# All of attention's matmuls on 64-row halves of the array, with two banks used crosswise

## The diff under test

Every matmul of P times V and of the fill work is split into two of 64 rows, as the scores are already. While the upper half of the array adds to one bank, the lower half adds to the other; in a second step the halves trade banks. P times V is done for two units at once, step 0 after the score of an odd unit and step 1 after the next score; the last two units still use 128 rows. Fill work takes banks 6 and 7 together (Q with K, two tiles of V, the two halves of an output row), and each accumulation has two phases with a semaphore between them. Six P buffers replace four. The pieces of fill work are spread by an estimate of each unit's slack, and stand ahead of P times V where a group begins. The bound goes by DMA: the norms' maxima of all partitions are stored to memory and loaded into every partition, VectorE takes their maxima there, and GpSimd computes the root and the factor. Left out of the diff: V and the output projection, which use `halves` as Q and K do, the new semaphores, the memory layout, and VectorE's and GpSimd's side of the same order.

```diff
 def fill_of(c):
 
+
+    def both(kind, *key):
+        return [(kind,) + key + (ph, i) for ph in range(2) for i in range(4)]
+
+    if c < ND - 1:
+        order = [both("qk", c + 1, si) for si in range(NB)]
+        if c < 4:
+            order = [order[0], both("v", 4 * c)] + order[1:]
+        early = [p for o in order for p in o]
+        late = both("v", 4 * c + 2) if c < 4 else []
+        placed = [(0.78 * (i + 1) / len(early), p) for i, p in enumerate(early)]
+        placed.append((0.82, ("nrm", c + 1)))
+        placed += [(0.84 + 0.15 * (i + 1) / len(late), p) for i, p in enumerate(late)]
+        return placed
...
 def attention_walk():
 
+
+
+
+
     due = {}
+    exp_us = {512: 1.115, 384: 0.904, 256: 0.689, 128: 0.45}
     for c in range(ND):
         lo = c * PER_PAIR
-        cost = [0.2 + 0.00167 * UNITS[u][4] for u in range(lo, lo + PER_PAIR)]
-        total = sum(cost)
+        weight = []
+        for u in range(lo, lo + PER_PAIR):
+            slack = exp_us[UNITS[u][4]] - 0.65 * UNITS[u][4] / 512
+            begins = u % 2 == 1 and u >= 3 and (u - 3) in GROUP_BEGIN
+            ends = u % 2 == 0 and u >= 4 and (u - 3) in GROUP_END
+            weight.append(slack + (0.6 if begins or ends else 0.0))
+        total = sum(weight)
         todo = fill_of(c)
         done = 0.0
         for i in range(PER_PAIR):
             u = lo + i
-            done += cost[i]
+            done += weight[i]
             yield ("score", u)
             if u >= 1 and is_diag(u - 1):
                 yield ("mask", u - 1)
-            if u >= 3:
-                yield ("av", u - 3)
+            now = []
+            while todo and todo[0][0] <= done / total + 1e-9:
+                if now and todo[0][1][-2:] == (1, 0) and now[-1][-2:] == (0, 3):
+                    break
+                now.append(todo.pop(0)[1])
+            begins = u % 2 == 1 and u >= 3 and (u - 3) in GROUP_BEGIN
+            if begins:
+                yield from now
+            if u % 2 == 1 and u >= 3:
+                yield ("av", u - 3, 0)
+            if u % 2 == 0 and u >= 4:
+                yield ("av", u - 4, 1)
                 if u - 3 in GROUP_END:
                     g = GROUP_END[u - 3]
                     yield ("fin", g)
@@ -111,11 +116,15 @@
                     due.setdefault(u + 11, []).append(("scale", g))
             for ev in due.pop(u, []):
                 yield ev
-            while todo and todo[0][0] <= done / total + 1e-9:
-                yield todo.pop(0)[1]
-    yield ("mask", NU - 1) if is_diag(NU - 1) else ("none",)
-    for u in range(NU - 3, NU):
-        yield ("av", u)
+            if not begins:
+                yield from now
+            if ("nrm", c + 1) in now:
+                due.setdefault(u + 1, []).append(("bst", c + 1))
+                due.setdefault(u + 3, []).append(("bld", c + 1))
+                due.setdefault(u + 5, []).append(("bmx", c + 1))
+        yield from (p for _, p in todo)
+    yield ("av", NU - 4, 1)
+    yield ("avf", NU - 2)
     yield ("fin", GROUP_END[NU - 1])
...
+        def halves(c, key, ph, i, ready, done, parts):
+
+            if ph == 0 and i == 0:
+                claim(6)
+                claim(7)
+                for w in ready:
+                    pe.wait_ge(*w)
+            if ph == 1 and i == 0:
+                n["fh"] += 1
+                pe.wait_ge(m_fh, n["fh"])
+            for kc in (2 * i, 2 * i + 1):
+                for k in range(2):
+                    u = (k + ph) % 2
+                    r = slice(64 * k, 64 * k + 64)
+                    lhs, rhs = parts(u, kc)
+                    m = pe.matmul(bank(6 + u), lhs[r, :], rhs[r, :],
+                                  start=(ph == 0 and kc == 0), stop=(ph == 1 and kc == ND - 1),
+                                  skip_group_check=True)
+                    if ph == 1 and kc == ND - 1:
+                        m.then_inc(done, 1)
+            if ph == 0 and i == 3:
+                m.then_inc(m_fh, 1)
+
+        def qk_halves(c, si, ph, i):
+            halves(c, si, ph, i, [(m_wqk[c % 3], 16 * (c // 3 + 1))], m_qp,
+                   lambda u, kc: (wqk_at(c, "qk"[u])[:, 128 * kc:128 * (kc + 1)], xt(si, kc, 0, 512)))
+            if ph == 1 and i == 3:
+                n["qk"] += 2
+                bank_free[6] = (m_qe, n["qk"] - 8 - 1)
+                bank_free[7] = (m_qe, n["qk"] - 8)
+
...
+        def norms(c):
+
+            for k in range(2):
+                b = 6 + k
+                claim(b)
+                pe.wait_ge(m_sq, 8 * c + 7 + k)
+                for si in range(NB):
+                    m = pe.matmul(bank(b)[32 * si:32 * (si + 1), :], ONES[:, 0:32],
+                                  s_q2[:, 2048 * k + 512 * si:2048 * k + 512 * (si + 1)],
+                                  start=True, stop=True, tile_position=(0, 32 * si),
+                                  skip_group_check=True)
+                m.then_inc(m_np, 1)
+                bank_free[b] = (m_nx, 2 * c + k + 1)
...
+                v0, step = ev[1:]
+                swap = (v0 // 2 + step) % 2
+                g = 4 * UNITS[v0][0] + UNITS[v0][1]
+                if step == 0:
+                    pe.wait_ge(m_ex, v0 + 2)
+                    if is_diag(v0 + 1):
+                        pe.wait_ge(m_mk, DIAG_NO[v0 + 1])
+                    if v0 in GROUP_BEGIN:
+                        pe.wait_ge(m_ve, VE0 if g < 16 else 2 * VE0)
+                        claim(4)
+                        claim(5)
+                        if g > 0:
+                            pe.wait_ge(m_oc, 2 * g)
+                else:
+                    pe.wait_ge(m_ah, v0 // 2 + 1)
+                for u in (v0, v0 + 1):
+                    c, b, kt, off, w = UNITS[u]
+                    for k in range(2):
+                        i = (k + swap) % 2
+                        r = slice(64 * k, 64 * k + 64)
+                        m = pe.matmul(bank(4 + i)[:, off:512], v_at(kt, c)[r, 64 * i:64 * i + 128],
+                                      p_at(u)[r, 512 * i:512 * i + w],
+                                      start=(step == 0 and u in GROUP_BEGIN),
+                                      stop=(step == 1 and u in GROUP_END), skip_group_check=True)
+                    if step == 1:
+                        m.then_inc(m_av, 1)
+                if step == 0:
+                    m.then_inc(m_ah, 1)
+            elif ev[0] == "avf":
+                pe.wait_ge(m_ex, ev[1] + 2)
+                pe.wait_ge(m_av, ev[1])
+                for u in (ev[1], ev[1] + 1):
+                    c, b, kt, off, w = UNITS[u]
+                    for i in range(2):
+                        m = pe.matmul(bank(4 + i)[:, off:512], v_at(kt, c)[:, 64 * i:64 * i + 128],
+                                      p_at(u)[:, 512 * i:512 * i + w], start=False,
+                                      stop=(u in GROUP_END), skip_group_check=True)
+                    m.then_inc(m_av, 1)
...
     def p_at(u):
-        return s_p[:, 1024 * (u % 4):1024 * (u % 4 + 1)]
+        return s_p[:, 1024 * (u % 6):1024 * (u % 6 + 1)]
...
                 act.wait_ge(m_sc, u + 1)
-                if u >= 4:
-                    act.wait_ge(m_av, u - 3)
+                if u >= 6:
+                    act.wait_ge(m_av, u - 5)
...
-        def norm_max(w, c):
-            i = 2 * c + (w == "k")
-            v.wait_ge(m_np, i + 1)
-            col = 4 * (c % 2) + 2 * (w == "k")
-            v.reduce_max(qkmb[:, col:col + 1], bank(fb()), axis=AX.X).then_inc(m_nx, 1)
+        def norm_max(c):
+            for k in range(2):
+                v.wait_ge(m_np, 2 * c + k + 1)
+                if k == 0 and c >= 2:
+                    v.wait_ge(m_ns, 16 * (c - 1))
+                v.reduce_max(qkm[:, 2 * (c % 2) + k:2 * (c % 2) + k + 1], bank(6 + k),
+                             axis=AX.X).then_inc(m_nx, 1)
 
         def bound_max(c):
-            v.wait_ge(m_tp, c + 1)
-            v.reduce_max(Bw[:, 2 * c:2 * c + 2],
-                         bank(fb())[0:1, 0:256].rearrange("p (i n) -> p i n", i=2),
+            v.wait_ge(m_nl, 16 * (c + 1))
+            if c >= 2:
+                v.wait_ge(m_nb, c - 1)
+            v.reduce_max(bmx[:, 4 * (c % 2):4 * (c % 2) + 2], s_bb[:].rearrange("p (n w) -> p w n", w=2),
                          axis=AX.X).then_inc(m_tx, 1)
 
-        def bound_out(c):
-            v.wait_ge(m_bp, c + 1)
-            v.tensor_copy(nB[:, c:c + 1], bank(fb())[:, 0:1]).then_inc(m_nb, 1)
...
+        def bound(c):
+
+            b = bmx[:, 4 * (c % 2):4 * (c % 2) + 4]
+            g.wait_ge(m_tx, c + 1)
+            step(g.tensor_tensor(b[:, 2:3], b[:, 0:1], b[:, 1:2], ALU.mult))
+            step(g.tensor_tensor(b[:, 3:4], b[:, 2:3], half, ALU.pow))
+            g.tensor_scalar(nB[:, c:c + 1], b[:, 3:4], -QSCALE, None, ALU.mult).then_inc(m_nb, 1)
 
...
+        def norms_store(c):
+            sp.wait_ge(m_nx, 2 * c + 2)
+            sp.dma_start(dBnd[c],
```

(164 more changed lines are left out.)

47 lines of the change are left out of this document (15 added, 32 removed).

## The program it belongs to

```python
def attn(x):                       # b=8, s=2048, d=1024, 16 heads of 64
    q, k, v = (split_heads(x @ W + b) for W, b in ((Wq, bq), (Wk, bk), (Wv, bv)))
    scores = einsum('bhqd,bhkd->bhqk', q, k) / sqrt(64)
    p = softmax(where(causal, scores, -inf))
    return merge_heads(einsum('bhqk,bhkd->bhqd', p, v)) @ Wo + bo

def ffn(x):                        # weights are int32 times 1/127
    return (silu(x @ wg.T) * (x @ wu.T)) @ wd.T

x = x + layernorm(attn(layernorm(x)))
x = x + layernorm(ffn(layernorm(x)))
```

## Baseline

| What | us |
|---|---|
| median of 3 runs | 1178.18 (1175.69 to 1179.07) |
| profiled execution, its time | 1177.35 |
| profiled execution, span of its slowest core | 1175.8 (cores 1164.8 to 1175.8) |
| TensorE (PE) busy in the span | 1029.4 (88%) |
| ScalarE (ACT) busy in the span | 461.9 (39%) |
| first exponential of attention begins | 113.56 |
| last exponential of attention begins | 583.12 |
| a DMA of the reciprocals to 64 partitions, issue to landing | 2.9 |
| shortest idle of ScalarE between two exponentials that follow one another | 0.18 |
| exponential of a unit with 512, 384, 256, 128 queries | 1.11, 0.90, 0.69, 0.47 |

### One profiled run, no edit

How to read it: one execution, slowest core, us unless ns; L and a number is a source line. 1 busy time by engine, 2 the same in 40 slices (tenths; PEclk the granted TensorE clock), 3 DMA queues, 4 the chain that set the end, 5 groups by cost and what they waited for, 6 DMA issues and landing times.

```text
span 1175.8 us, 16071 instructions; the slowest of 8 cores (1164.8 to 1175.8 us)
## 1 busy us (share of the span) xinstructions
PE 1029.4 (88%) x4952; PEld 415.6 (35%) x4952; DVE 433.1 (37%) x793; ACT 461.9 (39%) x522; POOL 196.2 (17%) x354
## 2 busy tenths in 40 slices
PE   0677989889898988887965899999999999999997
PEld 0333323232222222221332444444444444444443
DVE  1343445353534443442775851212121212222222
ACT  0544766665666868676522352111111111010111
POOL 3224202121111211110323321000000000011011
PEclk9988999999999999998988999999999999999999
DMA  7440311101012201103147437333333231023331
GB/s 166 126 126 13 60 28 30 28 20 38 20 38 55 38 20 37 29 11 100 46 134 167 156 97 165 62 54 54 56 67 66 46 54 19 22 104 108 108 108 54
DMA packets 36209, 80.26 MB, mean 68 GB/s; under 512 B 12896, under 2 KB 13024, under 8 KB 35872
## 3 DMA queue, kind: packets, MB, share of 16 engines
q0 software_dynamic: 9424, 27.27, 14.2%
q1 hardware_dynamic: 25984, 50.74, 13.3%
q10 hardware_dynamic: 720, 1.22, 0.3%
HBM read 89.43 MB, written 17.04 MB: 91 GB/s over the span
## 4 chain that ended last, share of the span: by engine, by line
PE 70%; DVE 9%; DMA 9%; issue 5%; ACT 5%; POOL 1%; SPq 1%; ACTq 0%; DVEq 0%; POOLq 0%
PE ps L641 14%; PE ps L624 14%; PE ps L617 13%; PE ps L558 8%; PE ps L439 7%; PE ps L539 5%; PE ps L427 4%; ACT s_p L702 3%; DMA s_xs<-x 3%; DVE s_oab L846 3%; PE ps L595 2%; DMA s_bo<-bor 2%; DVE s_q L860 2%; DMA den<-s_oab 1%; DMA s_r<-inv 1%
## 5 line engine op out<-in xcount | busy, mean ns | idle before, releaser
L702 ACT ACTIVATE s_p<-ps,s_small 128x1024 bf16<-128x1024 f32 (+1 forms) x320 | 308.1, 987 | 156.4 <-PE ps L539 151.8
L558 PE MATMUL ps<-s_p,s_v 128*128 128x512 bf16 (+3 forms) x640 | 182.4, 360 | 44.6 <-DVE s_oab L846 44.3
L624 PE MATMUL ps<-s_xt,s_gu 128*128 128x512 bf16 x768 | 183.0, 381 | 6.4 <-DVE s_h L896 6.4
L617 PE MATMUL ps<-s_xt,s_gu 128*128 128x512 bf16 x768 | 181.4, 379 | 0.0
L641 PE MATMUL ps<-s_wd,s_h 128*128 128x512 bf16 x768 | 165.9, 379 | 0.0
L896 DVE TENSOR_TENSOR s_h<-s_stg,ps 128x512 bf16<-128x512 bf16 x96 | 66.0, 688 | 247.3 <-PE ps L624 247.3
L723 ACT ACTIVATE s_stg<-ps 128x512 bf16<-128x512 f32 x96 | 57.3, 597 | 242.0 <-PE ps L617 242.0
L439 PE MATMUL ps<-s_xt,s_wqk 128*128 128x512 bf16 x512 | 144.3, 387 | 1.5 <-ACT s_xt L672 1.5
L539 PE MATMUL ps<-s_q,s_k 64*128 64x512 bf16 (+3 forms) x640 | 117.7, 363 | 8.3 <-ACT s_p L702 6.6
L624 PEld LDWEIGHTS ps<-s_xt,s_gu 128*128 128x128 bf16 x768 | 75.2, 98 | 98.6 <-issue 9.4
L641 PEld LDWEIGHTS ps<-s_wd,s_h 128*128 128x128 bf16 x768 | 75.1, 98 | 90.6
(11 more groups left out here) (63 smaller groups left out, 675.7 us busy)
## 6 DMA issues: line engine op xcount, KB each, us to landing
s_xs<-x SPq DMA_DIRECT2D x48, 512.0 KB, 4.2
s_gu<-wgu POOLq DMA_DIRECT2D x24, 512.0 KB, 5.9
s_r<-inv SPq DMA_DIRECT2D x64, 128.0 KB, 2.9
x<-s_xs SPq DMA_DIRECT2D x16, 512.0 KB, 2.9
y<-s_xs SPq DMA_DIRECT2D x16, 512.0 KB, 2.9
s_wd<-wd POOLq DMA_DIRECT2D x24, 256.0 KB, 6.6
s_wqk<-wqk POOLq DMA_DIRECT2D x8, 512.0 KB, 7.1
s_wv<-wv POOLq DMA_DIRECT2D x2, 1024.0 KB, 14.0
```

Of the source, the lines that this page charges most:

```text
L558: m = pe.matmul(bank(4 + i)[:, off:512], v_at(kt, c)[:, 64 * i:64 * i + 128], p_at(u)[:, 512 * i:512 * i + w], start=(u in GROUP_BEGIN), s ...
L617: m = pe.matmul(bank(bg), s_gu[:, 2048 * (hc % 4) + 128 * kc: 2048 * (hc % 4) + 128 * (kc + 1)], xt(si, kc, 0, 512), start=(kc == 0), stop ...
L624: m = pe.matmul(bank(bg + 1), s_gu[:, 2048 * (hc % 4) + 1024 + 128 * kc: 2048 * (hc % 4) + 1024 + 128 * (kc + 1)], xt(si, kc, 0, 512), sta ...
L702: act.activation(dst, src, AF.Exp, bias=nB[:, c:c + 1], scale=QSCALE).then_inc(m_ex, 1)
```

## Timing with the edit

Slower: a run takes 5.7% more time than it did.

The kernel became slower: 1245.74 us against 1177.68 us, ratio 1.057 (95% interval 1.054 to 1.061). Both times are medians of four executions; ratios compare only executions that a slower state of one die did not disturb, so where the two disagree the ratio is the number to take.

A forecast was written before the change was run, and what follows sets the result against it. TensorE was taken to set the pace in attention, with ScalarE the next limit. 42 + 10 - 8 - 4 - 3 = 37 us off 1178 gave 1141 us, 8 times in 10 between 1105 and 1177.

The forecast's parts named there:

- The bound by DMA: At the first bound: two DMAs of about 3 us were to cost about 4 us.
- half matmuls in pairs stream at the full rate: On TensorE: half-array pairs should stream at the old rate, since weight loads on the two halves overlap.
- The strongest counter-case: On TensorE: if a half's load cannot hide, each pair takes 0.31 instead of 0.21 us, the kernel about 1215 us.
- The term for weight loads: At switches between 128-row and 64-row work: 0.1 us uncovered twice a unit, 64 us over 320 units, counted as 42.
- two thirds: Share of the 64 us counted, because in pairs with little fill work ScalarE's floor of about 337 us comes first.
- 0.18 of handover: Between ScalarE's exponentials: about 0.18 us each, 305 times, on top of their 282 us, as a floor.
- The gain before P times V: Fill work ahead of a group's first P times V recovers about 10 of 43 us spent on banks 4 and 5.
- Banks 6 and 7 taken together: In fill work: waiting for two evictions costs roughly 8 us in all.
- 42 + 10 - 8 - 3: Terms in us: weight loads 42, banks 4 and 5 10, banks 6 and 7 minus 8, semaphores between steps minus 3.

The follow-up runs named there:

- constant bound: The bound replaced by -16 for all pairs, leaving out its work: ratio 0.983 in the kernel after, 0.993 in the kernel before.
- the fastest kernel here: The kernel after with -16 as bound and fill work back on 128 rows, P times V left on 64-row halves: 1125.1 us, ratio 0.955.

## Afterwards

### Why the prediction was wrong

The forecast was 1141 us, faster by 37; the kernel took 1245.7, slower by 68. Point by point:

- **The bound by DMA was the step that failed, and it is the main cause.** The change also moved the exponentials' bound from two small matmuls and ScalarE to a store to memory and a load into all partitions. The forecast priced that at about 4 us, once, at the start, "by two DMAs of about 3 us". Put alone into the kernel before, it made 1250.8 us of 1180.2 (ratio 1.060); taken out of the kernel after and replaced by the old way, it left 1180.0 us (ratio 1.0006). Three things were missed. From the store's issue to the first use, the trip took 12.9 us at the first pair's end (8.9 and 4.0 us) and 11.3 to 14.6 us over all eight, not 6. It runs once a pair, and its place near the end of each pair was not held against the time left: at the first one 8.3 us of exponentials were left when the store was issued, and the bound took 15.4. And VectorE, which waits for it in order, also copies banks 6 and 7 out and masks P, so TensorE stands too. ScalarE stood 57.6 us before the seven later pairs, and 7.8 us more before the first. In each stand TensorE's clock fell to half and stayed there behind it; attention had 105 us of it instead of 34. The prices of stands and clock overlap and don't add up to the loss, since waits of before went in the same kernel, and how much of the loss is the late bound itself and how much VectorE's stand was not separated.
- **That half matmuls in pairs stream at the full rate was right.** A round of score, P times V and one piece of fill work took 1.08 us with no weight load uncovered. The strongest counter-case, that the load of a half cannot hide under that half's own matmul, did not occur. The Trainium skill, page "TensorEngine Tiling (Array Packing)", section "Key Properties", says that different tiles can execute weight loads and matmuls in parallel and that changing the mode drains the engine. The traces fit both rules: 1.08 us in one mode, and 0.10 us more at each change of mode in the kernel that mixes them, though they do not tell a drain from a weight load that nothing covers.
- **The term for weight loads, 64 us counted as 42, had nearly the right size by luck.** With a constant bound in both kernels, all work on halves took 44 us off TensorE's busy time in attention (409 to 365 us), and a calm round went from 1.29 us (with fill work on 128 rows) to 1.08. But the reason for counting two thirds was wrong. The forecast held that exponentials cannot follow one another faster than their 1.11 us plus 0.18 of handover; four of them took 4.13 us in the kernel after, 1.01 us from start to start, and already in the kernel before two took 2.12 us. The 0.18 us was a wait for scores, and ScalarE was not the limit that was thought.
- **The gain before P times V was under-priced.** The forecast had 10 us off the wait for the copies of banks 4 and 5. With the constant bound this wait fell from 38 us to 13 in 125 to 540 us.
- **Banks 6 and 7 taken together were priced at 8 us and cost several times that.** In all of attention, with the constant bound, TensorE's wait before fill work rose from 5 to 59 us, 54 us of it for VectorE's copies of these banks. With fill work on 128 rows, one bank at a time, no such wait is left, and the time fell from a ratio of 0.983 to 0.955, 34 us, though TensorE was busy 29 us longer. The Trainium skill, page "TensorEngine Tiling (Array Packing)", section "Restrictions and Gotchas", says that row tiling increases PSUM pressure and that different row tiles cannot use one bank at the same time. Crossing two banks is the answer to that rule, and this wait is its price. Gaps in the placement gave 10 of the 34 us back; which part of the other 24 lies in the copies that come in pairs, in the two phases of each accumulation or in the order was not separated.
- **So the expected gain was there in part.** Without any bound the change is worth 12 us (0.993 to 0.983), where 42 + 10 - 8 - 3 gave 41. With P times V alone on halves, and the new order and six buffers, it is worth 46 us (0.993 to 0.955), and fill work on halves takes 34 of them back. The new order, the six buffers and P times V on halves were not tried apart, so their shares stay open.

### What to carry to other kernels

Before a small computation is moved to a trip through memory, find who waits for it and what else that engine has to do: an in-order engine that waits 13 us for a few bytes holds up every copy that stands behind them in its queue. Hold the trip's latency, taken from DMAs in the same busy stretch, against the time from its issue to the first use, for each round and not only for the first. Hold a saving against the waits that it makes: 44 us less work on TensorE bought 12 us of time here, because the same scheme ties two banks together. And read an engine's limit from the starts of instructions that ran without idle time, not from a duration plus the smallest idle time shown.

### What the runs showed of the hardware

The size of a DMA said little of its time. The DMA view of the kernel after, 170 to 190 us (queue, count, KB, median us from issue to landing):

```profile
s_r<-inv SPq DMA_DIRECT2D x2, 128.0 KB, 6.7
s_bb<-bnd SPq DMA_DIRECT2D x1, 128.0 KB, 3.9
inv<-s_small SPq DMA_DIRECT2D x1, 4.0 KB, 1.4
bnd<-s_small SPq DMA_DIRECT2D x1, 1.0 KB, 8.8
```

A store of 1 KB took 8.8 us, issued 1.2 us behind the first of two loads to 64 partitions that took 6.7 us here and 2.9 us as the median of the run. That it queued behind them does not explain the whole. At the start of attention, with no such load ahead, the same store took 5.7 us and its load 5.5. In the kernel before with the bound by DMA, where each later store was issued 4 us or more behind these loads, the stores took 2.6 to 4.9 us but the loads that followed them 5.3 to 10.0, and the whole trip 10.4 to 13.5 us, hardly less than the 11.3 to 14.6 us of the kernel after. The cause stays open. The Trainium skill, page "DMA: Bandwidth & Descriptors", section "Anatomy of one DMA — SWDGE (gpsimd) path", gives about 2 us as the fixed part of one DMA, for a path that starts on GpSimd; this store went over another queue and took more than four times that, and the measurement decides.

In each of the eight stands of TensorE around the bound (7.2 to 10.4 us, in the kernel after) the granted clock fell to its lower level of 1.2 GHz, for 6.8 to 13.7 us, and at the first pair's end the half matmuls of P times V doubled from 0.43 to 0.85 us for four. In the fastest kernel here, with TensorE busy 393 of 424 us, the clock was 0.98; in the kernel after, busy 308 of 424, it was 0.92.

Exponentials of 128 x 1024 that showed 1.11 us each started 1.01 to 1.03 us apart when their scores were ready (four in 4.13 us, three in 3.16), so on ScalarE the sum of durations overstates the time that a run of instructions needs.
